# Routing of tokens moved into the attention around one Gelu, with half of the scatters, and the last norm's first block in halves

### What is the reference?

```python
h = concat([patches @ W + b, text_embedding], 1)             # 16 x 177 tokens, 192 channels
h = h + attention(layernorm(h))                              # 12 heads, two softmaxes, fp32
x = layernorm(h)
logits = gelu(x @ w1 + b1) @ w2 + b2                         # 8 experts
topv, topi = top_k(softmax(logits), 2)
z = gelu(einsum('bsh,ehd->bsed', x, down_w) + down_b)
moe = einsum of (z @ up_w) with the normalised gates of the two experts
out = h + layernorm(x + moe) * gamma + beta
```

### What does the change do?

Blocks are now of 4, 4, 4, 4, 3 and 4 tiles. For the first four blocks (sixteen tiles, in eight groups of two) the second norm and the router's hidden product are done tile by tile inside steps 24 to 95: TensorE's transposes go in front of a step's own, ScalarE's copies behind its second exponential and ahead of the semaphore that the next step's transposes wait for. At step 75 one Gelu covers three blocks, with 14 filler products on TensorE at step 79; logits, choice and positions of these blocks follow, and 24 scatters go from step 84 to step 100. Block 3's Gelu follows the last exponential; blocks 3, 4 and 5 are scattered behind the attention. The second copy of a tile's rows is no longer copied by a DMA: its row number is raised in place once the first scatter has landed (the last block alone keeps a copy). The residual is transposed anew after the routing. The splitting of expert weights, the loads that blank the table, and the placement of buffers move to fit. The last norm's first block is treated as two pieces, and its multiplication by gamma stands ahead of the next piece's scale. The unrolled slots are as before, but for four residual additions between the first two slots' weight copies and their row parts.

```diff
+BLOCKS = ((0, 4), (4, 4), (8, 4), (12, 4), (16, 3), (19, 4))
+PIECES = [(0, 0, 2), (0, 2, QSUB)] + [(n, 0, len(tiles_of(n))) for n in range(1, NQ)]
+EARLY_BLOCKS = 4
+GROUP = 2
+GROUP_AT = [24, 32, 42, 50, 60, 68, 80, 88]
+STATS_AT = {at + 2: g for g, at in enumerate(GROUP_AT)}
+NORMAL_AT = {at + 3: g for g, at in enumerate(GROUP_AT)}
+TOKENS_AT, FEATURES_AT, HIDDEN_AT = ({at + late + t: GROUP * g + t for g, at in enumerate(GROUP_AT) for t in range(GROUP)}
+                                     for late in (0, 5, 6))
+GELU_AT, GELU_BLOCKS = 75, 3
+LOGITS_OF = [77, 81, 85, 97]
+SCATTERS_AT = {84: range(0, 2), 86: range(2, 4), 88: range(4, 7), 90: range(7, 10), 92: range(10, 13), 94: range(13, 16),
+               96: range(16, 19), 98: range(19, 22), 100: range(22, 24)}
+LATE_AT = 94
+SWITCH_BUSY, ROWS_BUSY, RESULTS_BUSY = 14, 40, 46
...
 TensorE
+            def tile_tokens(t):
+                pe.wait_ge(h_added, batches_before(end_of(block_of(t))))
+                for c in range(2):
+                    tp(TILE_TOKENS[:, CP * c:CP * c + CP], hT[:, c, tokens_of(t)], ident[0:CP, 0:CP])
+            def tile_features(t):
+                pe.wait_ge(r_x2, t // GROUP + 1)
+                for c in range(2):
+                    tp(TILE_FEATURES[:, QT * c:QT * c + QT], x2[:, t, 1 + CP * c:1 + CP * c + CP], ident[:])
+            def tile_hidden(t):
+                for c in range(2):
+                    mm(TILE_HIDDEN, w1[:, c, :], xT_tile[t % GROUP][:, c, :], start=(c == 0), stop=(c == 1))
...
                 def scores(k):
+                    if PER * it + k == GELU_AT + 4:
+                        pe.wait_ge(exp1_a, PER * it + k - 1)
+                        keep_busy(bank[k % 2], SWITCH_BUSY)
...
                 def transposes(k):
                     pe.wait_ge(att_done, PER * it + k + 1)
                     wait(pe, exp2_done, PER * it + k)
+                    step = PER * it + k
+                    if step in TOKENS_AT:
+                        tile_tokens(TOKENS_AT[step])
+                    if step in FEATURES_AT:
+                        tile_features(FEATURES_AT[step])
+                    if step in HIDDEN_AT:
+                        tile_hidden(HIDDEN_AT[step])
...
                 def sums(g):
+                    for n in range(EARLY_BLOCKS):
+                        if PER * it + 2 * g + 3 == LOGITS_OF[n]:
+                            router_logits(n)
+                        if PER * it + 2 * g + 3 == LOGITS_OF[n] + 4:
+                            positions(n)
...
+            late_norm_in(NQ - 1)
+            pe.wait_ge(onorm_done, NPAIR // 2)
+            positions(NQ - 3)
+            keep_busy(bank[7], 4)
+            positions(NQ - 2)
+            keep_busy(bank[7], 3)
+            late_norm_out(NQ - 1)
+            keep_busy(bank[7], 2)
+            late_hidden(NQ - 1)
+            keep_busy(bank[7], 3)
+            pe.wait_ge(pos_read, NQ - 2)
+            router_logits(NQ - 1)
+            keep_busy(bank[7], 6)
+            counts()
+            positions(NQ - 1)
             pe.wait_ge(plan, 1)
-            keep_busy(54)
+            keep_busy(bank[7], 8)
+            for n in range(EARLY_BLOCKS):
+                residual_tokens(n)
+            keep_busy(bank[7], ROWS_BUSY)
...
 ScalarE
+            def tile_reads(step):
+                if step in TOKENS_AT:
+                    t = TOKENS_AT[step]
+                    wait(act, r_x2, t // GROUP)
+                    ins = fn(h_tile[:, t % GROUP, :], TILE_TOKENS, ACT.Copy)
+                if step in FEATURES_AT:
+                    t = FEATURES_AT[step]
+                    ins = fn(xT_tile[t % GROUP], TILE_FEATURES.rearrange("p (c n) -> p c n", c=2), ACT.Copy)
+                if step in HIDDEN_AT:
+                    t = HIDDEN_AT[step]
+                    n, s = block_of(t), place_of(t)
+                    ins = fn(hidden_of(n)[:, QT * s:QT * s + QT], TILE_HIDDEN, ACT.Copy)
+                return ins
+            def early_gelu():
+                act.wait_ge(exp2_done, GELU_AT + 1)
+                fn(g_early, g_early, ACT.Gelu, bias=b1).then_inc(g1_done, GELU_BLOCKS)
...
                 def exp2(k):
-                    fn(p_hi[k % 4][:], bank[4][:, 0:N], ACT.Exp).then_inc(exp2_done, 1)
+                    ins = fn(p_hi[k % 4][:], bank[4][:, 0:N], ACT.Exp)
+                    step = PER * it + k
+                    if step in TOKENS_AT or step in FEATURES_AT or step in HIDDEN_AT:
+                        ins = tile_reads(step)
+                    ins.then_inc(exp2_done, 1)
...
 VectorE, within a step
+            def routing(step):
+                if step in STATS_AT:
+                    group_statistics(STATS_AT[step])
+                if step in NORMAL_AT:
+                    group_normalised(NORMAL_AT[step])
+                for n, at in enumerate(LOGITS_OF):
+                    if step == at + 1:
+                        choose_best(n)
+                    if step == at + 2:
+                        choose_index(n)
+                    if step == at + 3:
+                        choose_experts(n)
+                    if step == at + 5:
+                        rows(n)
...
 VectorE, behind the attention
+            read_logits(NQ - 2)
+            choose_best(NQ - 2)
+            choose_index(NQ - 2)
+            late_statistics(NQ - 1)
+            read_positions(NQ - 3)
+            rows(NQ - 3)
...
 GpSimd
+            def second_ids(n):
+                tiles = tiles_of(n)
+                pool.wait_ge(first_scattered[n], 16 * len(tiles))
+                ids = x2[:, tiles.start:tiles.stop, 0]
+                g.tensor_tensor(ids, ids, shift_id.to_broadcast([QT, len(tiles)]), ALU.add).then_inc(bumped, 1)
+                pool.wait_ge(bumped, n + 1)
+            def routing(step):
...
+                if step in SCATTERS_AT:
+                    for j in SCATTERS_AT[step]:
+                        early_scatter(j)
...
-            for n in range(NQ):
-                if n + 2 < NQ:
-                    second_deviation(n + 2)
-                scatter_tokens(n)
+            late_deviation(NQ - 1)
+            late_scatters(NQ - 3, 0)
+            late_scatters(NQ - 2, 0)
+            late_scatters(NQ - 3, 1)
+            late_scatters(NQ - 2, 1)
+            pool.wait_ge(rows_done, NQ)
+            for t in tiles_of(NQ - 1):
+                scatter(x2[:, t, :], 0, t, x_scattered)
```

More of the change, by code:

```diff
@@ L101, in tiles_of, with block_of, place_of, whole_tiles @@
 def tiles_of(n):
-    return range(QSUB * n, min(QSUB * n + QSUB, QTILE))
+    first, count = BLOCKS[n]
+    return range(first, first + count)
+def block_of(t):
+    return [n for n in range(NQ) if t in tiles_of(n)][0]
+def place_of(t):
+    return t - tiles_of(block_of(t)).start
+def whole_tiles(n):
+    return len(tiles_of(n)) - (n == NQ - 1)
 def tokens_of(t):
@@ L168, in build @@
         wd_hi, wd_lo, wd_1 = (wd[:, k, :] for k in range(3))
-        x2 = [sb(f"x2_{k}", [QT, QTILE, XW]) for k in range(TOPK)]
+        g_early = w_up[0:CP, 0:E, :].rearrange("p e c -> p (e c)")
+        fill = w_up[:, E:2 * E, :].rearrange("p e c -> p (e c)")
         h2b = sb("h2b", [QT, QTILE, C])
@@ L318, in build @@
         y_scattered = [sem(f"y_scattered{u}") for u in range(YBUF)]
-        y_in = [sem(f"y_in{n}") for n in range(NQ)]
+        y_in = [sem(f"y_in{i}") for i in range(len(PIECES))]
         widened = sem("widened")
@@ L322, in build @@
             ("exp_ready", "exp_done", "gates", "gate_done", "diag_done", "y_mm", "scaled", "rescaled"))
-        expert_w_in = sem("expert_w_in")
+        expert_w_in = [sem(f"expert_w_in{u}") for u in range(2)]
         preset = sem("preset")
@@ L455, in loads @@
                     stacks((it + 1) % 2, (it + 1) * 2 * N)
+                if 2 * it < NWCHUNK:
+                    for chunk in range(2 * it, 2 * it + 2):
+                        sp.wait_ge(w_hi_done, 2 * (chunk - 1))
+                        sp.wait_ge(w_lo_done, 2 * (chunk - 1))
+                        weights(chunk)
+                blank(it)
             unrolled(loads)
+            sp.wait_ge(x_filled, 16 * FILLS)
+            sp.wait_ge(logit_mm, GELU_BLOCKS)
             load(w_up[:], a["w_up"], w_up_in)
-            sp.wait_ge(h_added, B)
-            for n in range(NQ):
[L462 to L467, removed]
+            sp.wait_ge(xn_done, NBLK + 2)
+            load(x2_again[:, :, 1:XW], x2[:, tiles_of(NQ - 1).start:QTILE, 1:XW], x2_copied)
+            for n in range(NQ - 1):
+                sp.wait_ge(first_scattered[n], 16 * len(tiles_of(n)))
+            sp.wait_ge(x_scattered, 16 * (TOPK * QTILE - tiles_of(NQ - 1).start))
             sp.wait_ge(plan_done, 1)
@@ L486, in block_rows, with piece_rows @@
                 return parts
-            for n in range(NQ):
+            def piece_rows(i):
+                n, lo, hi = PIECES[i]
+                return [(rows, slice(max(sub.start, lo), min(sub.stop, hi)), sub.start, width)
```

(189 more changed lines are left out.)

525 lines of the change are left out of this document (233 added, 292 removed).

### Where does the old version spend its time?

How to read it: one execution, slowest core, us unless ns; L and a number is a source line. 1 busy time by engine, 2 the same in 40 slices (tenths; PEclk the granted TensorE clock), 3 DMA queues, 4 the chain that set the end, 5 groups by cost and what they waited for, 6 DMA issues and landing times.

```text
span 545.7 us, 12842 instructions
## 1 busy us (share of the span) xinstructions
PE 485.3 (89%) x4178; PEld 372.8 (68%) x4178; DVE 390.9 (72%) x1330; ACT 323.8 (59%) x1142; POOL 197.6 (36%) x248
## 2 busy tenths in 40 slices
PE   6969876999999999999999987677768999999893
PEld 3445435778787878787878764443338999998592
DVE  3375637888999999999999856565726777775077
ACT  0214557989898989898989712111116777764043
POOL 6023642111313131313121524777731666666100
PEclk9978996999999999999999978888998999999998
DMA  8502797999795959595950002222232444442642
GB/s 278 123 2 80 174 248 206 206 266 297 139 281 116 295 111 296 103 288 109 253 202 2 3 29 81 99 91 87 74 86 68 125 139 128 143 126 72 225 177 102
DMA packets 63845, 80.88 MB, mean 148 GB/s; under 512 B 8744, under 2 KB 55390, under 8 KB 63582
## 3 DMA queue, kind: packets, MB, share of 16 engines
q1 hardware_dynamic: 58212, 69.78, 49.1%
q0 software_dynamic: 5568, 10.30, 5.5%
HBM read 37.15 MB, written 38.28 MB: 138 GB/s over the span
## 4 chain that ended last, share of the span: by engine, by line
PE 46%; DVE 21%; POOL 9%; issue 7%; DMA 6%; DVEq 4%; SPq 4%; ACT 2%; POOLq 0%; ACTq 0%
PE bank L747 5%; POOL x_slots L1551 4%; SPq L375 3%; PE bank L513 3%; DVE x_lo L1395 3%; DVE area_d L1202 3%; PE bank L706 3%; POOL area_b L1490 3%; DVEq L1387 3%; PE bank L668 2%; PE bank L673 2%; PE bank L684 2%; DMA qk_parts<-area_b 2%; PE bank L709 2%; PE bank L733 2%
## 5 line engine op out<-in xcount | busy, mean ns | idle before, releaser
L934 ACT ACTIVATE area_d<-bank,neg_max 128x177 f32<-128x177 f32 x288 | 117.0, 418 | 22.1 <-DVE neg_max L1185 20.6
L1202 DVE SCALAR_TENSOR_TENSOR area_d<-area_d,rsum,late 128x177 f32<-128x177 f32 x288 | 105.1, 420 | 0.2
L1525 POOL TENSOR_TENSOR rsum_rep<-rsum,one 128x256 f32<-128x256 f32 x48 | 29.4, 613 | 179.1 <-DVE rsum L1211 162.8
L1563 POOL DMA_INDIRECT y_tokens<-area_c,dest_i x60 | 57.5, 959 | 48.5 <-DVE area_c L1407 38.4
L934 ACT ACTIVATION_READ_ACCUMULATOR area_d<-bank,neg_max 128x1 f32 x288 | 61.3, 213 | 0.0
L1551 POOL DMA_INDIRECT x_slots<-x,row_i x46 | 46.7, 1015 | 20.3 <-issue 12.7
L941 ACT ACTIVATE area_d<-bank 128x369 f32<-128x369 f32 x96 | 45.9, 478 | 3.2 <-PE bank L691 2.6
L1190 DVE TENSOR_REDUCE neg_max<-bank 128x2 f32<-128x354 f32 x96 | 47.6, 496 | 0.0
L845 PE MATMUL bank<-w_up,area_c 128*128 x240 | 44.8, 331 | 0.3 <-ACT area_c L1017 0.3
L780 PE MATMUL bank<-ones_b 128*128 128x512 bf16 x172 | 44.2, 403 | 0.4 <-DVE count L1326 0.4
L1388 DVE CAST slot_w<-wd 128x768 fp32r x30 | 28.6, 953 | 21.1 <-issue 17.0
(11 more groups left out here) (195 smaller groups left out, 1262.6 us busy)
## 6 DMA issues: line engine op xcount, KB each, us to landing
x_slots<-area_c SPq DMA_DIRECT2D x27, 675.5 KB, 7.6
area_a<-qk_parts SPq DMA_DIRECT2D x64, 138.4 KB, 4.6
area_a<-qk_parts SPq DMA_DIRECT2D x64, 132.8 KB, 4.7
qk_parts<-area_b SPq DMA_DIRECT2D x18, 354.0 KB, 4.2
x_rows<-x_slots SPq DMA_DIRECT2D x30, 193.0 KB, 2.4
area_c<-y_tokens SPq DMA_DIRECT2D x8, 384.0 KB, 6.2
area_a<-in_x_patch SPq DMA_DIRECT2D x6, 392.0 KB, 6.0
hn_b<-area_h SPq DMA_DIRECT2D x16, 144.0 KB, 6.7
```

The lines of the kernel that those rows point to most:

```text
L934: ins = fn(e1[k % 2][:, w, :], src[w], ACT.Exp, bias=neg_max[k % 2][:, w:w + 1], accum_out=sum1[k % 2][:, w:w + 1])
L1202: ins = v.scalar_tensor_tensor(out=att[k % 2][:, at:at + N], in0=e1[k % 2][:, w, :], scalar=rsum1[k % 2][:, w:w + 1], in1=mask[:], op0=ALU ...
L1563: pool.indirect_dma_start(out=y_dram[:, :], out_offset=bass.IndirectOffsetOnAxis(ap=dest_i[:, i, h:h + 1], axis=0), in_=y_slot[i % YBUF][: ...
```

### How fast was the old version?

| What | Value |
|---|---|
| Time, median of 3 runs | 545.81 us |
| The profiled execution's own time | 547.49 us |
| Span of its trace | 545.7 us |
| Busy: PE, DVE, ACT, POOL | 485.3, 390.9, 323.8, 197.6 us |
| PE's granted clock, mean | 0.951 of full speed |
| Attention (steps) to the second norm and the routing | about 88 to 324 us |
| Routing and scatters into the table | about 324 to 405 us |
| Expert slots | about 405 to 498 us |
| Gather and last norm | about 509 us to the end |

### What happened to the run time?

Run time went down by 1.5%.

The kernel takes 538.22 us (median of 4 runs, 537.38 to 538.74), against 545.19 us for the kernel before beside it, 7 us faster. The ratio of the runs is 0.9847, 95% interval 0.9811 to 0.9884; the two medians alone give 0.9872, inside it. The span of the trace goes from 545.7 to 536.9 us, 8.8 us. Forecast were 530 us, in a range of 517 to 541.

What follows compares the result with a forecast made beforehand. The prediction held the attention's engines full and the kernel bound behind it by a serial tail, mostly GpSimd's 46 scatters. Its sum was 545.8 - 40 (tail) + 27 (attention) - 2.5 (last norm) = 530 us, range 517 to 541.

Steps and rivals of the forecast that it cites:

- The tail would shrink to 41 us and give back 40: Serial tail behind the attention, 81 us from last projection to first expert rows: shrinks to about 41 us, giving back 40.
- the 2 to 4 us kept for that: In the tail: TensorE's new transposes for the residual and its filler may add 2 to 4 us.
- The attention would pay 27 us: In the attention: all three engines are nearly full, so little of the moved work hides; it grows by 27 us.
- TensorE's 12 to 16 us for the tiles: In the attention: sixteen tiles' added work costs TensorE 12 to 16 us, and about as much on ScalarE and VectorE each.
- 8 for logits, choice and positions: In the attention: logits, choice of experts and positions of the early blocks add some 8 us.
- 5 for the Gelu: In the attention: the single Gelu, with a table load before it and one back behind it, adds some 5 us.
- TensorE's busy share as the sign of no room: Steady attention stretch of 154 us: TensorE is busy for 152.6 us, so no engine has room.
- The danger named: Attention: copies delay next transposes, scatters delay GpSimd's sum replication; it grows by 49 us, kernel takes 552 us; slower 0.08.
- The last norm would give 2.5 us by VectorE's earlier start: At the end: the first half block lets VectorE start about 2 us earlier; 2.5 us are taken off the sum.

### Why was the prediction right in its direction and 8 us too low?

The kernel is 7 us faster (545.19 to 538.22 us) because the serial tail behind the attention lost 40.3 us while the attention grew by 33.5 us: that balance is the main cause, read between the same instructions of both traces. The forecast of 530 us had the first number and missed the second.

- **The tail would shrink to 41 us and give back 40.** It shrank from 83.1 to 42.9 us. The parts were also as argued: 5.8 us from the last projection to the first of the remaining 22 scatters, 28.0 us of scatters at 1.27 us each, 4.8 us until the first rows were there. The rest is TensorE, which was still in its filler, 3.8 us behind the rows; the 2 to 4 us kept for that were right. With half of the filler the rows were taken up at once, and the tail took 39.5 us. With the 24 early scatters put back behind the attention the kernel took 558.86 us and the tail 62.9 us, so early routing and early scatters are worth 20 us each. By the same run the early routing without the early scatters makes the kernel slower by 1.9%.

- **The attention would pay 27 us.** This is the step that failed: it paid 33.5. The reason held, its size did not. The forecast was TensorE's 12 to 16 us for the tiles, 8 for logits, choice and positions, and 5 for the Gelu; nothing was set for waits or for the drain behind the last exponentials. TensorE was busy for 118.0 of 119.1 us where the twelve first tiles go in, and with its tile work issued twice the stretch grew by 10.4 us for 10.4 us of added busy time, 15.0 us for sixteen tiles over the whole attention. So 12 to 16 us for TensorE's part was right. Missing were the waits beside it: 11.2 us of the 13.9 in that stretch are TensorE's work, 2.7 us are new waits. The trace puts them to VectorE's normalised scores and outputs. With ScalarE's copies made twice the stretch grew by 3.8 us for 5.6 us more copying, so the copies have a part in them, but VectorE's own 10.3 us of added work was tried by no run, and how the waits divide stays open. An estimate at the rate of these twelve gives 18.6 us for sixteen tiles (13.9 x 16 / 12). The Gelu's stretch grew by 4.5 us (5 were forecast). The drain grew by 3.4 us, with the late block's hidden product (2.9 us) in front of the last output projection. What is left, 7.0 us, is for logits, choice and positions (8 were forecast). So two terms make the miss: waits of the tile work, by the estimate 4.6 us above the middle of 12 to 16, and the drain's 3.4 us. The clock has a share: in steps 88 to 95 it was granted at 0.92, and the same 220 products were busy for 19.6 us, against 18.0 where it stayed at 1.00.

- **TensorE's busy share as the sign of no room.** It was the right sign here. The Trainium skill, "Perfetto Trace Analysis", section "Identifying the Most-Contended Engine", would have TensorE's headroom judged by the busy share of its weight loads and its arithmetic rate, not by that of its matmuls. The weight loads were busy for 80% of the stretch (95.5 of 119.1 us), which would have left a fifth free. The added work was paid in full, so for work of this kind the measurement decides against that reading.

- **The danger named, copies in the chain and scatters ahead of the sum replication, to 552 us.** The first part is real but small: 3.8 us for copies made twice in twelve tiles. The second does not stand out of the spread: TensorE did wait 3.8 us for GpSimd's sums, but 1.8 us of that remained with all early scatters out, and the attention from step 24 on then took 209.2 us, where four traces with the scatters took 208.4 to 211.9.

- **The last norm would give 2.5 us by VectorE's earlier start.** Behind the first expert rows 2.0 us were gained, by other means, so the near agreement is luck. From the last landing to the last addition it was 34.0 us, now 33.0. With the first block whole it was 33.1 us, so the halves bring next to nothing: TensorE starts 1.2 us earlier and then waits for the second block's rows, 7.9 us behind the landing. With the old order of VectorE's multiplication by gamma it was 34.2 us in one trace, so the order brings that microsecond: VectorE's blocks came every 4.1 us, now it keeps up with TensorE's 3.9 us. From the first transposes of expert rows to that landing it is 1.2 us less than before (102.1 to 100.9 us), and this goes with TensorE's clock at the start of it: over its first 12.6 us it was granted 0.73 before and 1.00 now. In all five traces where the full filler ran up to the rows the clock there was 1.00 and the stretch took 100.7 to 100.9 us; with half of the filler it was 0.86 and 101.8 us, with the early scatters behind the attention 0.76 and 102.2 us.

### What carries over to other kernels?

Before work is moved into a stretch, price it at full cost on the engine that is busy there, and add the waits that its handovers bring; here that was a quarter on top of TensorE's own work. Work that is cheap on a free engine (the scatters: no cost beyond the spread of 3.5 us between traces, 20 us gained) is the part to move. But it could only move together with the dear part (the routing: about 33 us paid, 20 us gained), so neither half could be judged alone. When a tail gets shorter, filler that runs past the work it waits for becomes its last link. Cutting it gained 3.4 us here and gave 0.9 us back behind it, at a lower clock.

### What did the runs show of the hardware that was not expected?

- The same 62 matmuls from the last exponential to the last projection were busy for 10.3 us at a mean granted clock of 0.69 in the kernel after, and for 12.1 us at 0.59 with the scatters taken out of the attention (both between TensorE's two levels, 1.2 and 2.4 GHz). But with nothing changed ahead of them they were busy for 8.3 us at 0.89 in the trace of the kernel with the last norm's block whole. So that part moves by 2 us from trace to trace with the clock, and the scatters are not shown to be a cause of it; why the clock was granted differently stays open.
- What TensorE does ahead of the expert rows shows in the clock behind them. With 40 filler products right up to the rows it was granted 1.00 (the level of 2.4 GHz) over the next 12.6 us, in five traces. After standing still for 1.3, 4.1 and 20.3 us it was granted 0.86, 0.73 and 0.76, and the stretch to the last landing took 0.9 to 1.3 us longer.
- ScalarE's second copy of the same tile, directly behind the first, adds about half of its own duration: 34 more copies of 0.28 to 0.38 us added 5.6 us of busy time.
